# Sampling part of a deformable convolution on TensorE instead of by gathers, in a four-layer kernel

**Profile.** The page is one execution under the profiler, slowest core; times in us unless marked ns, Lnnn a source line. Parts: engine busy times, 40 slices in busy tenths (PEclk is TensorE's granted clock), DMA queues, the critical chain, the costliest instruction groups (busy, mean ns, idle before and its releaser), DMA issues.

```text
span 24620.5 us, 134478 instructions
## 1 busy us (share of the span) xinstructions
PE 8167.7 (33%) x29640; PEld 5684.0 (23%) x29640; DVE 13057.5 (53%) x14494; ACT 3646.7 (15%) x7029; POOL 17750.1 (72%) x18468
## 2 busy tenths in 40 slices
PE   3002142531434224342334414353143422433144
PEld 2001121321323122231223212132132312312023
DVE  5434554457534675347644486445753467534544
ACT  1000000113001220013101130011300122000214
POOL 4777777777777777777777777777777777777720
PEclk6555566665766557665666656666576655655566
DMA  2222222232222222232222322223222222222211
GB/s 83 66 73 80 65 79 78 82 92 81 76 80 87 85 81 78 77 93 78 79 81 77 96 72 82 79 81 94 79 76 80 87 85 79 70 65 79 67 55 38
DMA packets 1066501, 1916.65 MB, mean 78 GB/s; under 512 B 329201, under 2 KB 568049, under 8 KB 1066098
## 3 DMA queue, kind: packets, MB, share of 16 engines
q0 software_dynamic: 591360, 1213.34, 18.3%
q1 hardware_dynamic: 474738, 699.17, 8.5%
HBM read 1587.18 MB, written 324.01 MB: 78 GB/s over the span
## 4 chain that ended last, share of the span: by engine, by line
POOL 72%; issue 24%; PE 2%; DVE 1%; ACT 1%; DMA 0%; POOLq 0%; SPq 0%; ACTq 0%; DVEq 0%
POOL gath L660 72%; PE psP L886 1%; PE psF L886 1%; PE psM L886 0%; ACT wx L806 0%; DMA big<-in_embT,r 0%; ACT R L711 0%; PE psO L886 0%; DVE r L1200 0%; DVE big L1192 0%; DVE m L1197 0%; DVE wx L1327 0%; DVE samp L1529 0%; PE psM L952 0%; POOLq L657 0%
## 5 line engine op out<-in xcount | busy, mean ns | idle before, releaser
L660 POOL DMA_INDIRECT gath<-table,win x18432 | 17719.7, 961 | 5834.3 <-issue 5834.3
L1522 DVE TENSOR_TENSOR gath<-gath,psW 128x4608 f32<-128x4608 f32 x512 | 2532.7, 4947 | 6655.5 <-DMA gath<-table,win 6655.5
L1529 DVE TENSOR_REDUCE samp<-gath 128x128 f32<-128x4608 f32 x512 | 4066.0, 7941 | 3.2
L874 ACT ACTIVATE sT<-psS 128x256 f32<-128x256 f32 x256 | 98.3, 384 | 10160.9 <-PE psS L1102 10160.9
L806 ACT ACTIVATE wx<-big,nb,x1c 128x1024 f32<-128x1024 f32 x1024 | 1259.6, 1231 | 2047.3 <-DVE dn L1327 2020.8
L1327 DVE CUSTOM_DVE_ANT_0 wx<-wx,big 128x1024 f32<-128x1024 f32 x1024 | 1244.4, 1224 | 431.3 <-ACT wx L806 382.5
L886 PE MATMUL psF<-w_in,stg 128*128 128x256 f32 x4352 | 1293.5, 465 | 268.3 <-ACT stg L838 246.6
L1102 PE MATMUL psS<-cst,samp 128*128 128x128 f32 x512 | 145.5, 378 | 3468.5 <-DVE samp L1529 3468.2
L886 PE MATMUL psP<-wx,R 128*128 128x256 f32 x3072 | 1197.1, 547 | 152.4 <-ACT R L711 139.2
L886 PEld LDWEIGHTS psF<-w_in,stg 128*128 128x128 f32 x4352 | 1025.5, 240 | 527.6 <-issue 298.8
L886 PE MATMUL psM<-big 128*128 128x128 f32 x7168 | 1025.1, 311 | 147.5 <-DVE big L1219 147.5
(11 more groups left out here) (186 smaller groups left out, 13354.0 us busy)
## 6 DMA issues: line engine op xcount, KB each, us to landing
gath<-table,win POOLq DMA_INDIRECT x18432
xp<-x SPq DMA_DIRECT2D x384, 512.0 KB, 4.2
table<-R SPq DMA_DIRECT2D x238, 512.0 KB
x<-xp SPq DMA_DIRECT2D x128, 512.0 KB, 2.9
R<-in_xT SPq DMA_DIRECT2D x112, 512.0 KB, 5.1
sampling<-wout SPq DMA_DIRECT2D x64, 720.0 KB, 3.6
win<-sampling SPq DMA_DIRECT2D x256, 180.0 KB, 2.4
xr<-in_xT SPq DMA_DIRECT2D x256, 128.0 KB, 2.3
```

The lines of the kernel that those rows point to most:

```text
L660: pool.indirect_dma_start(gath[:, slot, k, :], None, table[:, :], bass.IndirectOffsetOnAxis(ap=win[:, slot, k:k + 1].bitcast(U32), axis=0))\
L1522: dve.tensor_tensor(quads, quads, wps[:, 4 * j * HK:4 * (j + 1) * HK].unsqueeze(2) .broadcast_to([P, HK * 4, GC]), ALU.mult).then_inc(S["c ...
L1529: return dve.tensor_reduce(samp[:, j * P:(j + 1) * P].rearrange("p (g c) -> p g c", g=G // 2), gath[:, slot, j * HK:(j + 1) * HK, :].rearr ...
```

**Starting point.**

| | before |
|---|---|
| median of 3 runs | 24612.07 us (24603.5 to 24622.07) |
| the profiled execution's own time | 24622.36 us |
| its span | 24620.5 us |
| GpSimd busy | 17750.1 us (72%) |
| VectorE busy | 13057.5 us (53%) |
| TensorE matmuls busy | 8167.7 us (33%) |
| ScalarE busy | 3646.7 us (15%) |
| indirect gathers | 18432 |
| granted TensorE clock, mean | 0.623 of full speed |

**Computes.**

```python
def _L0_conv_ref(inputs, ...):
    x_proj = inputs @ w_in + b_in
    x1 = gelu(layernorm(depthwise_conv3x3(inputs)))
    offset = (x1 @ w_off + b_off).reshape(B, H, W, G, K2, 2)      # G = 8, K2 = 9
    mask = softmax((x1 @ w_mask + b_mask).reshape(B, H, W, G, K2), axis=-1)
    px = (PAD + arange(W)) + (kx + offset[..., 0])
    py = (PAD + arange(H)) + (ky + offset[..., 1])
    samp = _bilinear_gather(pad(x_proj), px, py)                  # four corners of each point
    out = sum(samp * mask, over the 9 points)
    return out @ w_out + b_out

x = x + _L0_conv_ref(_gn(x), ...)
x = x + codebook(_gn(x))            # argmin over 1024 codes, then take
x = x + linear_attention(_gn(x))    # 8 heads, softmax over keys and over channels
# last layer: x0, x1, x2 = three scalars of each token of _gn(x)
#   sm = softmax(x0[:, :, None] * x1[:, None, :], axis=1); gate = sigmoid(sum_n x2[n] sm[n, m])
x = x + gate * _gn(x)
```

**Patch.** For groups 0 and 1 (DG = 2), points 0 to 7 (KD = 8) are no longer gathered. For each point the bilinear weight of an image position (y, x) is a product of two "hats", relu(1 - |y - py|) times the mask and relu(1 - |x - px|). `dense_rows` brings positions and masks of 64 tokens to partitions with selection matmuls; ScalarE builds hat rows `Ld` and `Rd`, 128 columns for each of four blocks, in two buffers; TensorE multiplies them into dense weights in the one PSUM bank `psD`, VectorE copies those to `Sd`, and 32 accumulating matmuls contract them with the image `Td`, which is held in SBUF. `tail` adds the result to the transposed sum. The 56 other points (NE) are gathered as before. To make room, the pairwise exponentials of the last layer live in PSUM in pieces of 512 columns instead of SBUF pieces of 1024; its gate is applied once per chunk in the channel-major layout, and the output is written in that layout and transposed on the host; the attention context accumulates in PSUM instead of SBUF.

```diff
+DG, KD = 2, 8
+NV = 4 * DG * KD
+NE = GK - DG * KD
+NORMAL = NE - DG
+UNITS = 2 * DG
+BLKS, BUFS = 4, 2
@@ the schedule, in one tile
                         def tile(k):
                             if not sampling:
                                 return
+                            if k % 2 == 0:
+                                do("dense_rows", n, par, half, k // 2)
+                            do_sum(k)
+                            for u in ((k,) if UNITS == 4 else (k // 2,) if k % 2 else ()):
+                                do("dense_build", n, u)
+                                do("dense_unit", n, b, u)
+                            if k == 3:
+                                do("tail", n, b, first + s)
...
@@ GpSimd
-                    for k in range(GK):
+                    for k in range(NE):
@@ ScalarE
+            def dense_build(n, u):
+
+                hf, g = u // DG, u % DG
+                act.wait_ge(S["d_scal"], n * 2 + (hf + 4))
+                for i in range(2):
+                    v = (n * UNITS + u) * 2 + i
+                    to = (u * 2 + i) % BUFS
+                    act.wait_ge(S["d_out"], v * 2 + 2)
+                    hold(act)
+                    for blk in range(BLKS):
+                        at_blk = i * BLKS + blk
+                        act.activation(Ld[:, to, blk, :], const("rowy"), ACT.Abs, scale=-1.0,
+                                       bias=scal[:, at_blk, DG + g:DG + g + 1])
+                        ins = act.activation(Rd[:, to, blk, :], const("rowx"), ACT.Abs, scale=-1.0,
+                                             bias=scal[:, at_blk, g:g + 1])
+                    ins.then_inc(S["d_abs"], 1)
+                    act.wait_ge(S["d_abs"], v + 1)
+                    hold(act)
+                    for blk in range(BLKS):
+                        at_blk = i * BLKS + blk
+                        act.activation(Ld[:, to, blk, :], Ld[:, to, blk, :], ACT.Relu,
+                                       scale=scal[:, at_blk, 3 * DG + g:3 * DG + g + 1],
+                                       bias=scal[:, at_blk, 2 * DG + g:2 * DG + g + 1])
+                    act.activation(Rd[:, to, :, :], Rd[:, to, :, :], ACT.Relu, scale=-1.0, bias=1.0)\
+                        .then_inc(S["d_built"], 1)
@@ the pairwise exponentials of the last layer, ScalarE and VectorE
-                for j in range(4):
-                    act.wait_ge(S["a_ttr"], m * 4 + j + 1)
+                for j in range(CHUNKS):
+                    act.wait_ge(S["a_ttr"], m * CHUNKS + j + 1)
                     hold(act)
-                    act.activation(ex[:, j % 2, :], x02[:, 0, j * 1024:(j + 1) * 1024], ACT.Exp,
+                    act.activation(psP[:, j % 2, :], x02[:, 0, j * CHUNK:(j + 1) * CHUNK], ACT.Exp,
...
-                for j in range(4):
-                    dve.wait_ge(S["a_x"], m * 4 + j + 1)
-                    dve.tensor_tensor_reduce(ex[:, j % 2, :], ex[:, j % 2, :], x02[:, 1, j * 1024:(j + 1) * 1024],
-                                             1.0, 0.0, ALU.mult, ALU.add, dn[:, 1, j:j + 1]).then_inc(S["a_ttr"], 1)
+                for j in range(CHUNKS):
+                    dve.wait_ge(S["a_x"], m * CHUNKS + j + 1)
+                    dve.tensor_tensor_reduce(psP[:, j % 2, :], psP[:, j % 2, :], x02[:, 1, j * CHUNK:(j + 1) * CHUNK],
+                                             1.0, 0.0, ALU.mult, ALU.add, dn[:, q, 1, j:j + 1]).then_inc(S["a_ttr"], 1)
@@ TensorE
+            def dense_rows(n, slot, half, hf):
+                pe.wait_ge(S[f"of{slot}"], (half + 1) * 16)
+                pe.wait_ge(S["d_ev"], (n * UNITS + hf * DG) * 4 + 1)
+                sel = const("sel")
+                for blk in range(8):
...
+                    ins = mm(psD[:, blk * NV:(blk + 1) * NV], sel[r, j:j + P], win[r, slot, NW:NW + NV])
+                ins.then_inc(S["d_rows"], 1)
+
+            def dense_unit(n, b, u):
+                hf, g = u // DG, u % DG
+                for i in range(2):
+                    v = (n * UNITS + u) * 2 + i
+                    of = (u * 2 + i) % BUFS
+                    pe.wait_ge(S["d_built"], v + 2)
+                    for f in range(2):
+                        pe.wait_ge(S["d_ev"], v * 2 + (f + 1))
+                        r = slice(f * 64, f * 64 + 64)
+                        for blk in range(BLKS):
+                            ins = mm(psD[:, blk * P:(blk + 1) * P], Ld[r, of, blk, :], Rd[r, of, blk, :])
+                        ins.then_inc(S["d_out"], 1)
+                pe.wait_ge(S["t_ld"], (b + 1) * (2 * DG * 16))
+                pe.wait_ge(S["d_ev"], (n * UNITS + u) * 4 + 5)
+                pe.wait_ge(S["d_add"], n + 1)
+                for x in range(32):
+                    ins = mm(psO[g * GC:(g + 1) * GC, C + hf * 64:C + (hf + 1) * 64], Td[:, g, x, :], Sd[:, :, x],
+                             x == 0, x == 31)
+                ins.then_inc(S["d_con"], 1)
@@ VectorE
             def sum_a(n, slot, half, part, turn):
                 dve.wait_ge(S["w_ps"], n + 1)
-                dve.wait_ge(S[f"gath{part}{slot}"], (turn + 1) * (GK * 16))
+                dve.wait_ge(S[f"gath{part}{slot}"], (turn + 1) * (NE * 16))
                 products(n, slot, 0)
+            def dense_rows(n, slot, half, hf):
+                h = n * 2 + hf
+                dve.wait_ge(S["d_rows"], n * 4 + (hf * 2 + 2))
+                hold(dve)
+                dve.tensor_tensor(picked.rearrange("p (m k) -> p m k", k=KD),
+                                  psD[:, 0:8 * NV].rearrange("p (m k) -> p m k", k=KD),
+                                  const("rowk").unsqueeze(1).broadcast_to([P, 8 * 4 * DG, KD]), ALU.mult)\
+                    .then_inc(S["d_pick"], 1)
+                dve.wait_ge(S["d_pick"], h + 1)
+                dve.wait_ge(S["d_built"], (n * UNITS + hf * DG) * 2 + 1)
+                hold(dve)
+                dve.tensor_reduce(scal[:, :, :].rearrange("p b m -> p (b m)"),
+                                  picked.rearrange("p (m k) -> p m k", k=KD), AX.X, ALU.add).then_inc(S["d_scal"], 1)
+
+            def dense_unit(n, b, u):
+                dve.wait_ge(S["d_con"], n * UNITS + (u + 1))
+                for f in range(4):
+                    dve.wait_ge(S["d_out"], (n * UNITS + u) * 4 + (f + 1 + 2 * BUFS))
+                    hold(dve)
+                    i, q = f // 2, f % 2
+                    dve.tensor_copy(Sd[:, i * 32:(i + 1) * 32, :]
+                                    .rearrange("p (b q a) x -> p q b (a x)", q=2, a=4)[:, q, :, :],
+                                    psD[:, :].rearrange("p (b n) -> p b n", b=BLKS))\
+                        .then_inc(S["d_ev"], 1)
+
             def tail(n, b, tile):
+                dve.wait_ge(S["sT_ready"], n + 1)
+                dve.wait_ge(S["d_con"], (n + 1) * UNITS + 1)
+                hold(dve)
+                dve.tensor_tensor(sT[0:DG * GC, 0, :], psO[0:DG * GC, C:C + P], sT[0:DG * GC, 0, :], ALU.add)\
+                    .then_inc(S["d_add"], 1)
```

More of the change, by code:

```diff
@@ L37 @@
 NW = GK + 4 * GK
+DG, KD = 2, 8
[4 more added lines that the diff above has]
+BLKS, BUFS = 4, 2
+FAR = 1e4
 TILES = N // P
@@ L83, in constants, with base_points @@
     c[:, COLS["mhalf"]] = -0.5
-    return c
+    tok, half, k = p // 16, p // KD % 2, p % KD
+    col = np.arange(P)[None]
+    c[:, COLS["rowy"]] = np.where(col // H == half[:, None], col % H + 1, FAR)
+    c[:, COLS["rowx"]] = np.where(col // 32 == tok[:, None] % 4, 2 * (col % 32) + half[:, None] + 1, FAR)
+    c[:, COLS["rowk"]] = np.arange(KD)[None] == k[:, None]
+    c[:, COLS["sel"]] = p[:, None] % 32 // 8 * 8 + p[:, None] % 8 == np.arange(BLKS * P)[None] // P * 8 + np.arange(BLKS * P)[None] % P // 16
+    return c
+def base_points():
+    p = np.arange(P)
+    ky, kx = np.meshgrid(np.arange(3) - 1, np.arange(3) - 1, indexing="ij")
+    base = np.stack([1 + (p % W)[:, None] + kx.reshape(1, -1), 1 + (p // W)[:, None] + ky.reshape(1, -1)], -1)
+    return np.broadcast_to(base[:, None], (P, G, K2, 2)).reshape(P, -1).astype(np.float32)
 class Steps:
@@ L211, in build @@
         rden = sb("rden", [P, CH])
-        dn, dn2 = sb("dn", [P, 2, 4]), sb("dn2", [P, 2])
-        rec, feat, gex, gate = (sb(k, [P, 1]) for k in ("rec", "feat", "gex", "gate"))
-        gate1 = sb("gate1", [P, 1])
+        dn, dn2 = sb("dn", [P, QT, 2, CHUNKS]), sb("dn2", [P, QT, 2])
+        rec, feat, gex, gate, gate1 = (sb(k, [P, QT]) for k in ("rec", "feat", "gex", "gate", "gate1"))
         xmm = sb("xmm", [P, 2])
@@ L239, in scores_of @@
             return (psPf, psFf)[q % 2]
-        psS = pb("psS", [P, 2, CH, P])
+        psS = pb("psS", [P, 512])
+        psSt = psS[:, 0:C].rearrange("p (h n) -> p h n", h=CH)
+        wps = psS[:, C:C + 4 * NE]
+        psD = pb("psD", [P, 512])
         psO = pb("psO", [P, 512])
-        psW = pb("psW", [P, 512])
-        wps = psW[:, 0:4 * GK]
         psM = pb("psM", [P, 512])
@@ L297, in tile, with do_sum @@
                                 return
```

(96 more changed lines are left out.)

221 lines of the change are left out of this document (116 added, 105 removed).

**Outcome.** Run time went up by 58.9%.

The changed kernel takes 39116.89 us, median of three runs (39109.27 to 39125.14), against 24612.07 us before: a ratio of 1.589 (95% interval 1.586 to 1.593). The prediction had the direction right and the size wrong: 26400 us, range 22900 to 28800.

A forecast was written before the change was run, and what follows sets the result against it. VectorE's in-order path was to replace GpSimd's gathers as limit: 60 us a tile plus rounds 34, picks 5, builds and contraction 3, less 3 for waits, is 99; 99 x 256 + 1058 = 26400 us, range 22900 to 28800.

The forecast's parts named there:

- GpSimd's gathers set the time before and stop doing so: GpSimd's gather queue: 72 gathers take 92.0 us a tile; the 56 left take 71.6 us, no longer the limit.
- VectorE's own path without dense work is 60 us a tile, 5.7 us less than before: VectorE's in-order path: 66 us a tile without gather waits, less 5.7 us for smaller multiplies and reduces.
- A round takes 2.1 us, 34 us a tile: TensorE and VectorE at psD: four block multiplies, a copy and two hand-overs, 16 times a tile, neither doing other work.
- Builds and contraction add 3 us a tile: ScalarE builds, 4 to 6.5 us against two rounds, and 128 short TensorE matmuls: about 3 us more a tile.
- The picks add 5 us: VectorE's path: the two row picks add about 5 us a tile.
- Waits for TensorE's other results shrink, 3 us off: VectorE's path: shrinking TensorE waits take 3 us a tile off, from 102 to 99 us.
- The strongest way to a faster kernel: a denser TensorE gets the higher clock: TensorE: rounds take 1.6 us, waits shrink, builds hide; 85 us a tile, 22800 us; faster had chance 0.30.

**Why the prediction was right in direction and wrong in size.**

The main cause: the dense weights are made in 16 rounds a tile through one PSUM bank, in which TensorE and VectorE take turns in program order, behind a build on ScalarE. With these rounds, copies and builds left out the changed kernel took 25249 us instead of 39117: they cost 13868 us, 54 us a tile. The rest of the dense work (position picks, the contraction with the image, the add) costs 4632 us, 18 us a tile. With no dense work at all, and 56 gathers a tile, the kernel took 20617 us, 3995 us less than before. 24612 - 3995 + 13868 + 4632 = 39117; the three steps were measured one after the other, with one execution each, so the sum closes by construction.

The direction came out for the reason given: VectorE's in-order path, with the new chain on it, took the place of the gathers. What failed is the price of that chain. I had put 39 us of dense work on top of 60 us a tile (42 us, less 3 us for shrinking waits); measured are 82.9 us on top of 65.8. No single term carries the miss: the rounds, the picks, and the builds with the contraction were each 11 to 15 us too low. On VectorE's path, in us a tile:

| | I had | measured |
|---|---|---|
| path without dense work or gather wait | 60 | 65.8 |
| rounds: matmuls, copy, two hand-overs | 34 | 45.3 |
| row picks with the wait for them | 5 | 16.9 |
| waits for builds and contractions | 3 | 17.7 |
| other waits and the add | -3 | 3.0 |
| sum | 99 | 148.7 |

148.7 is (39117 - 1058) / 256, where 1058 us is what lies outside the rhythm of the tiles. The 82.9 us are the 72.3 us that the dense work costs in time (18500 / 256) and the 10.6 us of waiting for gathers that it filled.

- *GpSimd's gathers set the time before and stop doing so.* Right: its wait for VectorE is 19341 us after, and VectorE's wait for gathers fell from 6655 to 30 us. The floor of 71.6 us a tile, 56 gathers at the pace before, held outside attention, which ran at 93 us a tile even without dense work.
- *VectorE's own path without dense work is 60 us a tile, 5.7 us less than before.* Too low. Without dense work it was (20617 - 1058 - 2709) / 256 = 65.8 us, about as long as before (66 us). VectorE's busy time did fall, from 13057.5 to 11930.7 us, 4.4 us a tile, but its waits other than for gathers grew by nearly as much. Those for the pairwise exponentials, now in pieces of 512 columns, grew from 382.5 to 793.7 us.
- *A round takes 2.1 us, 34 us a tile.* By the trace VectorE spends (11404.0 + 2829.8) / 4096 = 3.48 us on a round, waits and copy: matmuls 1.93, copy 0.69, hand-overs 0.21, and 0.65 for builds or for a contraction still running. The copy and the hand-overs were as put; the matmuls were mis-sized. I had 4 x 0.31 us, from a group of 7168 matmul instructions that come 32 at a time without a pause. There 0.31 us is one instruction from start to end, and they overlap: 1025.1 us for 7168 is 143 ns each. A block takes two instructions, so a round is 8 x 143 ns = 1.14 us at that pace, and that 1.24 us came so near is luck. In a round TensorE stops for 0.9 us each time, and mostly runs at 1.2 GHz: 2.07 us, against 1.16 us at 2.4 GHz. At the full clock throughout, the rounds would hold (1.93 - 1.16) x 4096 = 3150 us less of matmuls, an estimate from these two durations.
- *Builds and contraction add 3 us a tile.* This is the term that was furthest off: 10.3 us a tile of waits inside the rounds and 7.4 us for the last contraction. I had named the 128 matmuls without giving them a duration. The 32 contraction matmuls of a unit take 7.23 us, 29 us a tile; with one in place of 32 the kernel gained 2903 us, 11.3 us a tile. Part of them hides beside VectorE's own work (over one contraction in the attention stage VectorE was busy for 6.05 of 7.20 us), and TensorE's other matmuls then took 2129 us more, at a mean clock of 0.581. With builds of four one-column passes the kernel gained 2062 us, 8 us a tile.
- *The picks add 5 us.* VectorE is busy with them for 2.8 us a tile but waits 3617 / 256 = 14 us for the selection matmuls. Of these 14 us at most 5 are the selection matmuls themselves (1289.8 us); the rest is what stands ahead of them in TensorE's order. Here VectorE waits 9.90 us, through 2 us in which TensorE waits for ScalarE, 5.55 us of matmuls for the next image's offsets and 2.26 us of selection:

```profile
13218.82 5.55 PE L970 MATMUL psF<-w_om,R 128*128 128x216 f32 x16 [5.25 <-ACT R L911]
13224.30 2.26 PE L970 MATMUL psD<-win,cst 32*128 32x64 f32 x16
...
13226.70 0.69 DVE L1693 TENSOR_TENSOR Ld<-psD,cst 128x512 f32<-128x512 f32 x1 [9.90 <-PE psD L970]
```

  The wait hardly fell with one contraction matmul in place of 32 (3393 us), so it is mostly not the contraction that stands ahead. What the picks cost alone was not measured.
- *Waits for TensorE's other results shrink, 3 us off.* They grew: the seven largest add up to 3424 us before, 4260 us without dense work and 5132 us with it. The one for the attention layer's result alone went from 994.6 to 2644.2 us.
- *The strongest way to a faster kernel: a denser TensorE gets the higher clock.* TensorE became nearly twice as busy (60% against 33%) and its mean clock rose from 0.623 to 0.659 only. It is the rounds that kept it down: without them, their copies and builds TensorE was busy for 63% of the span at a mean clock of 0.747. The Trainium skill, "TensorE: Matmul & The Clock Gate", section "A second HAM failure mode: psum-queue depth-cycling", tells of a kernel whose clock swings between the two levels because TensorE micro-idles between groups of matmuls. The trace here agrees: 1.16 and 2.07 us for the same round, a few us apart.

ScalarE's builds are not what sets the pace: with them nearly gone the kernel still took 37055 us. With one block a round in place of four, so with a quarter of the rounds' matmuls, it took 35295 us, and with both together 32690 us. The remaining 7441 us of the rounds (13868 - 6427) are copies, hand-overs, one block a round and what is left of the builds; in that kernel the copies are 2825 us and the rounds' matmuls 2982 us. How much the copies and hand-overs cost alone was not measured, nor the clock by itself, nor was a second bank for `psD` tried; the kernel's other PSUM tiles take seven banks. The contraction loads weights of 32 columns, where most other matmuls load 128; the Trainium skill, "TensorE: Matmul & The Clock Gate", section "Part 3: Packing small matmuls — row/col tiling", says that such small matmuls can run side by side at different positions of the array. No run here shows it.

**What to carry to other kernels.**

When work moves from one queue to a chain of several in-order engines, count each round trip at the pace of the whole loop, with the matmuls at the clock they will have there, and put a measured duration on every group of small matmuls, however short one seems: here 128 of them were 29 us a tile. At every new wait in program order, count also what stands ahead in the other engine's order: the picks kept VectorE busy for 2.8 us a tile and waiting for 14.

Compare the sum, waits included, with the gap in which the engine now waits for the old bottleneck (26 us a tile), not with its idle share. VectorE was idle for 47% of the span before, and its busy time rose by only 2407 us, 9.4 us a tile; yet its path grew by 83 us a tile, since it stands still through each step of the chain. In these rounds no step overlaps the next: with one bank TensorE's next matmuls wait for VectorE's copy. A chain that overlaps with itself, over two banks, is the thing to try; no run here shows what it would gain.

**What the runs showed of the hardware.**

- A round of eight matmul instructions (64 x 128 weights, 128 columns, float32) took 1.16 us at the full clock and 2.07 us at half. The contraction, 64 instructions with 128 x 32 weights and 64 columns, took 7.23 us in the codebook stage and in the attention stage alike, 113 ns each, though the mean granted clock of these stages is 0.71 and 0.59 (the column ahead of the last two):

```profile
core 0: us, PE busy (x) PEld busy (x) DVE busy (x) ACT busy (x) POOL busy (x), PEclk, DMA share, GB/s
...
9300.00:10350.00 1050.00, 715.33 (x4267) 599.65 (x4265) 423.62 (x462) 280.69 (x777) 367.34 (x390) 0.71 0.13 39
12750.00:14100.00 1350.00, 667.31 (x3788) 583.78 (x3786) 715.58 (x1344) 609.17 (x1505) 450.96 (x457) 0.59 0.13 37
```

  Inside one contraction, from 10020.85 us on, the granted clock was 0.50 for the first 2.15 us, with 20 matmul instructions, and 1.00 for the last 2.50 us, with 24: about 108 and 104 ns each. So its pace does not follow the clock; what sets it no run here shows.

- In this trace TensorE's clock rose while it ran without a pause and fell in the rounds: 0.50 at the start of that contraction and 1.00 at its end, 0.50 through four rounds with pauses of 0.9 us (13240.5 to 13252.4 us).
- Leaving matmuls out that run without a pause slows the others: with 7173 us of contraction gone the mean clock fell from 0.659 to 0.581, and the 512-column matmuls of the attention layer's projection went from 740 to 1024 ns. 2129 us of the busy time that was left out came back so. Leaving the rounds, copies and builds out did the reverse: 0.747.
